# Order of VectorE's row maxima and its other work within a half slot of a fused attention and gated feed-forward layer

### What does this kernel compute?

```python
q, k = rope(x @ Wq.T), rope(x @ Wk.T)             # heads of 8 features
attn = softmax(einsum('bhqd,bhkd->bhqk', q, k) * HEAD_DIM ** -0.5)
x = layernorm(x + einsum('bhqk,bhkd->bhqd', attn, v).merged() @ Wo.T)
h = silu(x @ w_gate) * (x @ w_up)                 # 256 -> 1024
h = h * (one of the two largest |h| of each group of 4)
x = layernorm(x + h @ w_down)
```

### Which lines change?

DVE took the row maximum of the first tile of a half slot, then did the work of the function between, then took the row maximum of the second tile. Now it takes both row maxima and does the work of between behind them. No instruction is added, removed or altered, and no other engine's program changes.

```diff
@@ -948,12 +948,11 @@
                     for half in range(2):
 
                         for i in (2 * half, 2 * half + 1):
-                            if i % 2 == 1:
-                                between(step, slot, half)
                             if slot < SLOTS - LEAD and bB.real:
                                 row_maximum(bB, 4 * (slot + LEAD) + i)
                             if slot >= SLOTS - LEAD and bM.real:
                                 row_maximum(bM, 4 * (slot + LEAD - SLOTS) + i)
+                        between(step, slot, half)
```

### Where does the old version spend its time?

The page is one execution under the profiler, slowest core; times in us unless marked ns, Lnnn a source line. Parts: engine busy times, 40 slices in busy tenths (PEclk is TensorE's granted clock), DMA queues, the critical chain, the costliest instruction groups (busy, mean ns, idle before and its releaser), DMA issues.

```text
span 1156.1 us, 20065 instructions
## 1 busy us (share of the span) xinstructions
PE 1076.9 (93%) x7331; PEld 590.3 (51%) x7331; DVE 921.5 (80%) x1876; ACT 716.3 (62%) x1036; POOL 461.2 (40%) x695
## 2 busy tenths in 40 slices
PE   7999999999999999999999999999999898989875
PEld 6744455554545454554545454544545354545554
DVE  3877689797998989897988889897988889892535
ACT  2046677676767666676767676676767566676511
POOL 4312012745175523644184524644283524234110
PEclk8999999999999999999999999999999898999987
DMA  5302300050003200140003100140004100000000
GB/s 195 46 5 42 54 3 12 27 79 4 21 20 50 42 3 19 34 75 2 21 21 60 31 11 12 37 70 2 20 3 68 23 11 10 3 21 2 19 10 9
DMA packets 22369, 34.54 MB, mean 30 GB/s; under 512 B 3584, under 2 KB 12928, under 8 KB 21888
## 3 DMA queue, kind: packets, MB, share of 16 engines
q1 hardware_dynamic: 22032, 32.88, 14.3%
q10 hardware_dynamic: 240, 0.39, 0.2%
HBM read 12.29 MB, written 4.19 MB: 14 GB/s over the span
## 4 chain that ended last, share of the span: by engine, by line
PE 66%; ACT 14%; DVE 10%; issue 4%; POOL 3%; SPq 1%; DMA 1%; ACTq 0%; POOLq 0%; DVEq 0%
PE ps_s L545 16%; ACT prob L723 11%; PE ps_o L561 11%; PE ma L653 10%; PE ma L641 5%; DVE row_max L833 5%; PE ma L642 4%; PE ma L643 4%; PE ma L517 3%; PE ma L627 3%; PE mb L574 3%; PE mb L595 2%; PE ps_m L531 2%; PE mb L610 1%; DVE hid L870 1%
## 5 line engine op out<-in xcount | busy, mean ns | idle before, releaser
L833 DVE TENSOR_REDUCE row_max<-ps_m 128x1 f32<-128x512 f32 x1024 | 664.2, 684 | 135.9 <-PE ps_m L531 129.4
L723 ACT ACTIVATE prob<-ps_s 128x1024 f32<-128x1024 f32 x512 | 524.9, 1025 | 301.9 <-PE ps_s L545 291.0
L545 PE MATMUL ps_s<-q_stack,k_stack 26*128 26x512 f32 x1024 | 267.6, 497 | 33.6 <-ACT prob L723 25.3
L561 PE MATMUL ps_o<-prob,v_aug 128*32 128x512 f32 x2048 | 276.6, 612 | 0.0
L545 PEld LDWEIGHTS ps_s<-q_stack,k_stack 26*128 26x128 f32 x1024 | 103.6, 182 | 323.7 <-ACT prob L723 253.3
L531 PE MATMUL ps_m<-k_stack,q_stack 24*128 24x512 f32 x1024 | 258.4, 497 | 4.0 <-DVE row_max L833 4.0
L641 PE MATMUL ma<-feat_rest,wgu_sb 128*128 128x256 f32 x512 | 158.7, 310 | 11.9 <-DVE hid L870 10.5
L642 PE MATMUL ma<-feat_high,wgu_sb 128*128 128x256 f32 x512 | 145.5, 284 | 0.0
L643 PE MATMUL ma<-feat_high,wgu_sb 128*128 128x256 f32 x512 | 145.4, 284 | 0.0
L653 PE MATMUL ma<-wd_sb,hid 128*128 128x256 f32 x512 | 131.6, 398 | 4.1 <-DVE hid L870 3.1
L641 PEld LDWEIGHTS ma<-feat_rest,wgu_sb 128*128 128x128 f32 x512 | 97.3, 190 | 45.9 <-DVE hid L870 28.6
(11 more groups left out here) (100 smaller groups left out, 1145.1 us busy)
## 6 DMA issues: line engine op xcount, KB each, us to landing
q_stack<-feat_hi SPq DMA_DIRECT2D x124, 64.0 KB
xT_sb<-in_xT SPq DMA_DIRECT2D x8, 512.0 KB, 3.7
xr<-in_x SPq DMA_DIRECT2D x16, 256.0 KB, 2.8
out<-xr SPq DMA_DIRECT2D x16, 256.0 KB, 2.2
q_stack<-feat_lo SPq DMA_DIRECT2D x62, 64.0 KB
k_stack<-feat_hi SPq DMA_DIRECT2D x64, 32.0 KB
prob<-in_wg SPq DMA_DIRECT2D x1, 1024.0 KB, 6.7
prob<-in_wu SPq DMA_DIRECT2D x1, 1024.0 KB, 8.7
```

What stands on the lines that cost most here:

```text
L545: mm = nc.tensor.matmul(ps_s[:, n % 2, :], k_stack[b.parity][rows, g // GROUPS, kt * P:(kt + 1) * P], q_stack[b.parity][rows, place:place ...
L561: mm = nc.tensor.matmul(ps_o[32 * at:32 * at + 32, :], v_aug[b.parity][:, kt, g, :], prob[:, (4 * quad + i) % 8, :], start=(kt == 0), stop ...
L723: nc.scalar.activation(prob[:, at:at + 2, :], ps_s[:, :, :], ACT.Exp, scale=SCALE).then_inc(exp_done, 1)
L833: nc.vector.tensor_reduce(row_max[:, q % 2, qt % 2, g, place % 4:place % 4 + 1], ps_m[:, n % M_BANKS, :], AX.X, ALU.max).then_inc(maxed, 1)
```

### How long did it take before?

| | before |
|---|---|
| median of 3 runs | 1159.43 us (1156.13 to 1160.39) |
| profiled execution, its own time | 1158.16 us |
| span of the profiled execution | 1156.1 us |
| PE busy | 1076.9 us (93%) |
| DVE busy | 921.5 us (80%), of which row maxima 664.2 us (1024 of 684 ns) |
| ACT busy | 716.3 us (62%), of which exponentials 524.9 us |
| POOL busy | 461.2 us (40%) |
| chain that ended last | PE 66%, ACT 14%, DVE 10%, issue 4% |

### What was predicted before the run?

The prediction took TensorE and DVE, tied by a loop through hid and ma, to bound the kernel where the change acts. 29 us for 62 handovers plus 10 us for 66 gave +39 us, 1198 us (1172 to 1222 in 8 of 10).

### Faster or slower?

The kernel now needs 2.2% more time.

The changed kernel takes 1183.75 us (median of 4 runs, 1181.90 to 1184.79) against 1157.78 us for the kernel before in the same comparison: a ratio of 1.0221, 95% interval 1.0193 to 1.0250. It is slower by 26 us. The profiled execution took 1184.21 us, its span is 1182.3 us, 26.2 us more than the span before.

The account below looks back on a forecast made before the run.

Parts of the forecast that it names:

- What bounds the slots: Slots with a gate and up product: TensorE (busy 93%) and DVE tied by one loop through hid, ma, burst and maxima.
- DVE works without a gap in these slots: In the slots that carry a gate and up product, DVE was said to work without a gap.
- The period: From hid to next hid in these slots: 4.25 us after the change against 3.78 us before.
- The count of handovers: Handovers of ma after hid: 128, of which 62 already wait and the other 66 have slack.
- their price: Each handover without slack loses 0.47 us, 29 us for 62; slack hides half or more for 66, another 10 us.
- Nothing comes back elsewhere: Outside the loop no time is regained, since the maxima are not waited for.
- TensorE hardly gains from an earlier second maximum: TensorE waited only 4.0 us in all for row_max and needs only the first tile's bank for the next burst.
- The other side: Burst and exponential set most of these slots' period, slack swallows 0.64 us, time near 1160 us; within 0.5% chance 0.09.

### Why was the prediction right, and where its sum was off?

The forecast was 39 us more, near 1198 us; measured were 26 us more, 1183.75 us.

**What bounds the slots: right, and the main cause of the loss.** The prediction said that in the slots with a gate and up product TensorE and DVE are tied by a loop, because the product has only one PSUM bank (ma), which hid sets free: hid, product, burst, row maxima, gate and hid. The change puts the second row maximum of the half slot into this loop. In the trace the periods from the end of one hid to the end of the next went from 3.96 us on average (3.71 to 4.32) to 4.30 us, 33.0 us more over the 98 periods that have row maxima beside them. That DVE works without a gap in these slots, as the prediction also said, fits 56 of the 98, whose timeline shows no gap; in the others it stood idle for 0.28 to 0.79 us. Moving gate and hid alone behind both maxima gave the loss by itself (ratio 1.0289, 1.0248 to 1.0331, periods 4.30 us); moving everything else and leaving gate and hid in place gave none (0.9992, 0.9968 to 1.0015). Cutting the second maximum to half its columns in the changed order shortened it by 0.27 us and the period by 0.27 us (53 of the 98 periods then took 4.01 to 4.08 us), and the kernel took 1169.38 us instead of 1183.75 us.

**The period: right.** The forecast was 2.19 us from hid to the tiles of maxima, 1.28 us for two maxima, 0.78 us for gate and hid, 4.25 us in all; measured 4.30 us, the 0.05 us being a handover left out of the sum.

**The count of handovers: too high; their price: near.** The prediction spread the loss over 128 handovers of ma from DVE to TensorE: 62 without slack at 0.47 us, as many as there were weight loads that waited for hid in the kernel before, and 66 others at an estimated 0.15 us, 39 us in all. A unit has only 7 periods from hid to hid, and the last two of the 16 units run when no row maxima are left, where the change adds nothing to the loop; 98 handovers remain. Of the 62 waits 53 lie there, and they mark the 53 shortest periods one for one: these lost 0.50 us each. The other 45 lost 0.15 us on average (31 of them 0.21 us and 14 of them 0.02 us). At the prediction's prices these 53 and 45 come to 31.7 us, against the 33.0 us measured. So the prices held, the second of them an estimate, which was in part luck; the 30 handovers too many were 7.4 us of the sum.

A weight load that waits is not yet lost time: in the 14 units with row maxima no matmul waited for hid in the kernel before. But it showed which handovers had no slack. After the change matmuls waited there 65 times, 26.5 us.

**Nothing comes back elsewhere: wrong.** Some 6.8 us did, and this is the other part of the miss. Only 1.0 us of it lies where both kernels had a granted clock of 1.00, in the first 11 stretches between the units (401.3 us before, 400.3 us after); with all of DVE's other work moved, but gate and hid left in place, these took 399.5 us. The rest lies later, from 901 us on in the kernel before, where both executions had stretches of a lower granted clock, and not the same ones. The largest piece is in the periods of the last unit; the rows are one stretch of the kernel before (first) and the same of the changed one, with start and end, length, busy time of PE, PEld, DVE, ACT and POOL, granted clock, DMA share and GB/s:

```profile
1113.60:1140.40 26.80, 14.89 (x84) 13.18 (x84) 12.08 (x35) 5.61 (x14) 0.94 (x2) 0.81 0.03 10
```

```profile
1142.90:1166.60 23.70, 11.88 (x84) 10.43 (x84) 12.02 (x35) 5.61 (x14) 0.94 (x2) 1.00 0.03 11
```

The same 84 matmuls took 14.89 us at a granted clock of 0.81 (a mixture of the levels of 1.2 and 2.4 GHz) and 11.88 us at 1.00 (2.4 GHz throughout). So this return is not owed to the order of DVE's work as such. Whether the change brings the higher clock stays open. All four executions of the changed kernel had a mean granted clock of 0.985 to 0.987, and those of the kernel before 0.973 to 0.985. But the same order with the second maximum cut to half its columns had 0.972 to 0.988 in ten executions. With gate and hid alone moved the stretch of the last unit had 0.81 again, and the kernel took 1192.74 us against the 1183.75 us of the whole change.

**TensorE hardly gains from an earlier second maximum: right.** Its matmuls waited 4.0 us for row maxima before and 0.0 us after.

**The other side, that bursts and exponentials would hide the later hid: it did not come true,** though it holds for some slots: of the 98 periods 14 took 4.29 to 4.32 us before and lost next to nothing, and 31 took 4.04 to 4.15 us and lost 0.21 us each. What set the length of these in the kernel before was not tested.

**A gap that repeats, and a busy share.** The Trainium skill, page Perfetto Trace Analysis, section Optimization Strategy, says that the same gap repeating on the engine that should be saturated can mean too little SBUF or PSUM for the next tile. This trace fits that: TensorE's matmuls stopped for hid 73 times, 37.1 us, at the single bank ma; a second bank for it was not tried. The section Identifying the Most-Contended Engine of the same page says that for the Tensor engine matmul busy share is not a good measure of how close one is to roofline; here TensorE reads 93% busy before and 91% after, with the same matmuls, and the share alone would not have told which wait had come in.

A trap beside it: POOL's wait for the compares grew from 200.7 to 226.9 us, by as much as the kernel. It is an effect: with gate and hid alone moved, and the compares in their old place, it was 222.2 us.

### What carries over to other kernels?

Where two engines hand one buffer back and forth, write down the loop through it and its length, and order an in-order engine's work by who is waiting: what frees the single buffer first, what has a spare buffer last. Here the first maximum frees the bank that the next burst needs, hid frees the bank that the next product needs, and the second maximum is needed by neither soon. That the second maximum costs little behind hid is shown: cut to half its columns there, the kernel took 1156.3 us instead of 1158.3 us. The part of the first one is only read from the rows of one order. With hid behind both maxima the kernel took 2.2% more; with gate and hid ahead of both maxima (a run in which the burst then waited for the first maximum) it took 2.8% more, so of the three places the one between the two maxima was the best.

Count a loss over the iterations in which the loop really has the moved piece in it, and price each group of them by its own period before. Here the waits of the weight loads told the groups apart: 53 handovers without slack lost 0.50 us each, 45 with slack 0.15 us each.

### What did the runs show of the hardware?

Half the columns do not halve a maximum: 128x512 took 685 ns and 128x256 415 ns, and two of the full ones back to back 1.29 us. The granted clock of the same stretch of the last unit was 0.81 in one kernel and 1.00 in another that differs only in the order of DVE's work, which moved 3 us. Between executions of one kernel, the changed order with the shorter second maximum, the time went broadly with the mean granted clock, from 1161.1 us at 0.988 to 1174.7 us at 0.972.
